# One block for the combination of routed rows, the normalising and the queries, keys and values of the second attention

## The edit

The three stages become one block, `combine_to_queries`, which works by eight groups of four tiles: as soon as the rows of a group are added, its variance is formed, its rows are normalised (now on ScalarE), turned and split, and its two query products are made, split and stored. The loads of the context, the weights and the mask are issued in the block of the routed experts. `keys_stack` is zeroed by eight DMAs from the zeroed `values_rest` and no longer by VectorE, and the mask row is written by ScalarE. The 48 copies that place the keys are issued between the stores of the queries. GpSimd adds the projection's bias to `x_sb` in eight pieces of four tiles between its gathers, no longer at once. The functions `combine`, `ContextKeys` and `context_queries` are removed. In the cut diff the declarations and the parts for keys and values, which compute as before, are left out.

```diff
@@ -1416,8 +1416,10 @@
                         sp.dma_start(stage[:, j, :].rearrange("p (c h) -> p c h", h=src.shape[2]), s).then_inc(loaded[j], 16)
 
                 load(0, True)
+                following.load(sp)
                 with sp.Fori(1, E0) as e:
                     load(e, False)
+                sp.wait_ge(following.loaded, 96)
 
             @block.gpsimd
             def _(pool):
...
+class ContextInputs:
...
+    def load(self, sp):
         sp.dma_start(self.c0[:, :, :], self.io["ctx_1024"][:, 0:P, :].rearrange("b p d -> p b d")).then_inc(self.loaded, 16)
...
+def combine_to_queries(nc, io, x_sb, ident, y_rows, slot, weight, sw, inputs, ks, vm, vt, q_hi, q_lo):
+    J, R, RQ = 2, 8, 4
+    GT, NG = 4, TT // 4
+    NU = KD * NG
...
+            @block.gpsimd
+            def _(pool):
+                def bias(g):
+                    pool.wait_ge(rows_ready, g + 1)
+                    if g == 0:
+                        pool.wait_ge(pb_loaded, 16)
+                    dst = x_sb[:, g * GT:(g + 1) * GT, :]
+                    pool.tensor_tensor(dst, dst, pb[:, :].rearrange("p (o d) -> p o d", o=1).broadcast_to([P, GT, D]), ALU.add).then_inc(biased, 1)
+                for n in range(TT * J):
+                    if n >= R:
+                        pool.wait_ge(added, n - R + 1)
+                    pool.indirect_dma_start(out=rows[:, n % R, :], out_offset=None, in_=y_rows,
+                                            in_offset=bass.IndirectOffsetOnAxis(ap=slot[:, n % J, n // J:n // J + 1].bitcast(U32), axis=0)
+                                            ).then_inc(arrived[n % R], 16)
+                    if n % 8 == 7 and n // 8 >= BIAS_LAG:
+                        bias(n // 8 - BIAS_LAG)
+                for g in range(NG - BIAS_LAG, NG):
+                    bias(g)
+                pool.wait_ge(biased, NG)
             @block.sync
             def _(sp):
                 sp.dma_start(w32[:, :, :], io["L1_xattn_q_w"].rearrange("(k p) n -> p k n", p=P)).then_inc(w_loaded, 16)
                 sp.dma_start(qb[:, :], io["L1_xattn_q_b"].rearrange("(k p) -> p k", p=P), allow_slow_non_contiguous=True).then_inc(b_loaded, 16)
                 sp.dma_start(pb[:, :], io["L1_xattn_proj_b"].rearrange("(o e) -> o e", o=1).broadcast_to([P, D])).then_inc(pb_loaded, 16)
+                sp.wait_ge(zeroed, 2)
+                for b in range(B):
+                    for h in range(2):
+                        sp.dma_start(ks[0:96, b, h * 4:(h + 1) * 4].bitcast(F32).rearrange("p q h s -> p (q h s)"),
+                                     vt[0:96].rearrange("p b g w -> p (b g w)")[:, 0:8 * S]).then_inc(ks_zeroed, 16)
+                def place(c, q, h):
+                    src = slice(q * 32 + h * HD1, q * 32 + (h + 1) * HD1)
+                    for j, half in enumerate((kh, kh, kl)):
+                        dst = slice(j * 32 + h * HD1, j * 32 + (h + 1) * HD1)
+                        sp.dma_start(ks[dst, :, c * 4 + q, h, :].bitcast(F32), half[src, c, :].bitcast(F32).rearrange("p (b s) -> p b s", b=B)).then_inc(placed, 16)
+                sp.wait_ge(kh_done, KD)
+                sp.wait_ge(kl_done, KD)
+                sp.wait_ge(ks_zeroed, 16 * 2 * B)
                 for n in range(NU):
+                    place(n // 8, n // 2 % 4, n % 2)
                     G, c = n // KD, n % KD
                     dst = (slice(c * P, (c + 1) * P), slice(G * 512, (G + 1) * 512))
                     sp.wait_ge(h_done, n + 1)
+                    sp.dma_start(q_hi[dst], qh[:, n % RQ, :].bitcast(F32)).then_inc(h_stored[n % RQ], 16)
                     sp.wait_ge(l_done, n + 1)
+                    sp.dma_start(q_lo[dst], ql[:, n % RQ, :].bitcast(F32)).then_inc(l_stored[n % RQ], 16)
+                sp.wait_ge(placed, 16 * KD * 4 * 2 * 3)
+                for i in range(RQ):
+                    sp.wait_ge(h_stored[i], 16 * (NU // RQ))
+                    sp.wait_ge(l_stored[i], 16 * (NU // RQ))
 
             @block.scalar
             def _(act):
+                def mask(b):
+                    act.activation(ks[96:97, b].rearrange("p q h s -> p (q h) s"),
+                                   inputs.m8[96:97, b * S:(b + 1) * S].rearrange("p (o s) -> p o s", o=1).broadcast_to([1, 16, S]),
+                                   ACT.Copy, scale=-BIG).then_inc(masked, 1)
...
+                def deviation(g):
+                    c = slice(g * GT, (g + 1) * GT)
+                    act.wait_ge(var_ready, g + 1)
+                    act.activation(root[:, c], ve[:, c], ACT.Sqrt).then_inc(root_done, 1)
+                def normal(g):
+                    act.wait_ge(inv_ready, g + 1)
+                    if g >= 2:
+                        act.wait_ge(turned, g - 1)
+                    for j in range(GT):
+                        t = g * GT + j
+                        ins = act.activation(xn[:, g % 2, j, :], x_sb[:, t, :], ACT.Identity, bias=shift[:, t:t + 1], scale=inv[:, t:t + 1])
+                    ins.then_inc(rows_ready, 1)
+                def high(g):
+                    act.wait_ge(turned, g + 1)
+                    if g >= 2:
+                        act.wait_ge(q_made, KD * (g - 1))
+                        act.wait_ge(x_lo, g - 1)
+                    for k in range(KD):
+                        ins = act.activation(xh[:, g % 2, k, :], bank[4 + g % 2 * 2 + k][:, :], ACT.Copy)
+                    ins.then_inc(x_hi, 1)
+                def query(n):
+                    act.wait_ge(q_made, n + 1)
+                    if n >= 2:
+                        act.wait_ge(l_done, n - 1)
+                    act.activation(qf[:, n % 2, :], bank[n % 4][:, :], ACT.Identity, bias=qbs[:, n % KD:n % KD + 1],
+                                   scale=HD1 ** -0.5).then_inc(q_full, 1)
+                    act.wait_ge(q_full, n + 1)
+                    if n >= RQ:
+                        act.wait_ge(h_stored[n % RQ], 16 * (n // RQ))
+                    act.activation(qh[:, n % RQ, :], qf[:, n % 2, :], ACT.Copy).then_inc(h_done, 1)
+                mask(0)
+                for b in range(B):
+                    copy_ctx(b)
                 act.wait_ge(w_loaded, 16)
                 act.activation(wh[:, :, :], w32[:, :, :], ACT.Copy).then_inc(w_hi, 1)
                 act.wait_ge(b_loaded, 16)
                 act.activation(qbs[:, :], qb[:, :], ACT.Copy, scale=HD1 ** -0.5).then_inc(b_scaled, 1)
                 act.wait_ge(b_scaled, 1)
+                mask(1)
+                for c in range(KD):
+                    keys(c)
+                for g in range(NG):
+                    deviation(g)
+                    normal(g)
+                    high(g)
+                    if 1 <= g <= 2:
+                        mask(g + 1)
+                    query(KD * g)
+                    query(KD * g + 1)
+                act.wait_ge(masked, B)
 
             @block.vector
             def _(dve):
+                step = Steps(dve, step_s)
+                def add(n):
+                    t, j = n // J, n % J
+                    dve.wait_ge(arrived[n % R], 16 * (n // R + 1))
+                    if j:
+                        dve.wait_ge(added, n)
+                    dve.scalar_tensor_tensor(out=x_sb[:, t, :], in0=rows[:, n % R, :], scalar=weight[:, j, t:t + 1],
+                                             in1=x_sb[:, t, :], op0=ALU.mult, op1=ALU.add).then_inc(added, 1)
+                def statistics(t):
+                    dve.wait_ge(added, J * t + 2)
+                    dve.bn_stats(stats[:, t, :], x_sb[:, t, :]).then_inc(stated, 1)
+                def variance(g):
+                    c = slice(g * GT, (g + 1) * GT)
+                    dve.wait_ge(stated, GT * (g + 1))
+                    for t in range(g * GT, (g + 1) * GT):
+                        step.done(dve.bn_aggr(mv[:, t, :], stats[:, t, :]))
+                    step.wait()
+                    dve.tensor_scalar(ve[:, c], mv[:, c, 1], EPS, None, ALU.add).then_inc(var_ready, 1)
+                def inverse(g):
+                    c = slice(g * GT, (g + 1) * GT)
+                    dve.wait_ge(var_ready, g + 1)
+                    inverse_root(None, dve, step, root_done, ve[:, c], root[:, c], inv[:, c], tmp[:, c], g + 1)
+                    dve.scalar_tensor_tensor(out=shift[:, c], in0=mv[:, c, 0], scalar=-1.0, in1=inv[:, c], op0=ALU.mult, op1=ALU.mult).then_inc(inv_ready, 1)
+                def low(g):
+                    dve.wait_ge(x_hi, g + 1)
+                    for k in range(KD):
+                        ins = dve.tensor_tensor(xl[:, g % 2, k, :], bank[4 + g % 2 * 2 + k][:, :], xh[:, g % 2, k, :].bitcast(F32), ALU.subtract)
+                    ins.then_inc(x_lo, 1)
+                def query_low(n):
                     dve.wait_ge(h_done, n + 1)
+                    if n >= RQ:
+                        dve.wait_ge(l_stored[n % RQ], 16 * (n // RQ))
```

(178 more changed lines are left out.)

125 lines of the change are left out of this document (15 added, 110 removed).

## The program it belongs to

```
x = x + _L0_ffn_ref(_layernorm(x), ...)      # routed part: two weighted expert rows added to each token
x = x + _L1_xattn_ref(_layernorm(x), ctx_1024, mask_BxS2_bk0, q_w, q_b, kv_w, kv_b, proj_w, proj_b)

def _L1_xattn_ref(x, context, context_mask, q_w, q_b, kv_w, kv_b, proj_w, proj_b):
    q = (x @ q_w + q_b).reshape(b, n, h, d)
    kv = (context @ kv_w + kv_b).reshape(b, s, 2, h, d)
    k, v = kv[:, :, 0], kv[:, :, 1]
    attn = einsum('bnhd,bshd->bhns', q, k) * scale
    attn = softmax(where(context_mask[:, None, None, :], -inf, attn))
    out = einsum('bhns,bshd->bnhd', attn, v).reshape(b, n, c)
    return out @ proj_w + proj_b
```

## The kernel as it stood

| what | value |
|---|---|
| time, median of 3 runs | 2847.83 us (2844.34 to 2849.08) |
| the profiled execution, its own time | 2853.03 us |
| its span | 2851.3 us |
| granted TensorE clock, mean of the span | 0.901 |
| busy: PE, PEld, DVE, ACT, POOL | 2272.8, 1642.3, 1913.9, 1196.8, 398.1 us |

### Profiler output for the unedited kernel

The page is one execution under the profiler, slowest core; times in us unless marked ns, Lnnn a source line. Parts: engine busy times, 40 slices in busy tenths (PEclk is TensorE's granted clock), DMA queues, the critical chain, the costliest instruction groups (busy, mean ns, idle before and its releaser), DMA issues. The chain is left out here.

```text
span 2851.3 us, 39026 instructions
## 1 busy us (share of the span) xinstructions
PE 2272.8 (80%) x13112; PEld 1642.3 (58%) x13113; DVE 1913.9 (67%) x3460; ACT 1196.8 (42%) x2869; POOL 398.1 (14%) x399
## 2 busy tenths in 40 slices
PE   5899999999999996488599799995155888831697
PEld 3555555555555553377488799994043444421586
DVE  6888887888788885865633455554566888777333
ACT  3544444444444442321022455552046777631132
POOL 0000000000000000200072322212621000013253
PEclk8999999999999998688799899997567999975699
DMA  3676676667666665300000544432524112042131
GB/s 98 146 155 148 143 156 148 139 148 153 144 151 153 141 155 120 103 1 0 0 1 1 144 131 129 128 98 67 115 97 97 35 33 44 1 163 74 56 94 59
DMA packets 129791, 283.01 MB, mean 99 GB/s; under 512 B 28392, under 2 KB 64219, under 8 KB 129644
## 3 DMA queue, kind: packets, MB, share of 16 engines
q1 hardware_dynamic: 111447, 236.32, 34.5%
q0 software_dynamic: 16464, 44.18, 6.2%
q10 hardware_dynamic: 1733, 0.64, 0.1%
HBM read 87.90 MB, written 37.09 MB: 44 GB/s over the span
## 5 line engine op out<-in xcount | busy, mean ns | idle before, releaser
L457 ACT ACTIVATE probs<-tile,neg_max 128x1178 f32<-128x1178 f32 x256 | 318.6, 1245 | 475.8 <-DVE neg_max L546 475.8
L546 DVE TENSOR_REDUCE neg_max<-tile 128x1 f32<-128x1178 f32 x256 | 351.4, 1373 | 161.3 <-PE tile L293 160.7
L333 PE MATMUL out_acc<-probsT,v_pair 128*64 128x256 f32 (+1 forms) x2560 | 385.2, 401 | 28.0 <-DMA probsT<-probs_blocks 27.9
L555 DVE STREAM_TRANSPOSE probs_blocks<-probs 128x1152 f32<-128x1152 f32 x256 | 341.8, 1335 | 0.0
L292 PE MATMUL tile<-k_high_low,q_high_twice 128*128 128x512 f32 (+1 forms) x768 | 290.4, 378 | 7.5 <-ACT probs L457 7.5
L293 PE MATMUL tile<-k_high_low,q_low 128*128 128x512 f32 (+1 forms) x768 | 251.8, 358 | 0.0
L333 PEld LDWEIGHTS out_acc<-probsT,v_pair 128*64 128x64 f32 (+1 forms) x2560 | 142.9, 136 | 163.6 <-issue 86.5
L292 PEld LDWEIGHTS tile<-k_high_low,q_high_twice 128*128 128x128 f32 x768 | 145.6, 190 | 119.5 <-issue 90.3
L2004 ACT ACTIVATE c_exps<-c_s,c_neg_max 128x154 f32<-128x154 f32 x512 | 192.7, 407 | 19.9 <-DVE c_neg_max L2051 18.2
L293 PEld LDWEIGHTS tile<-k_high_low,q_low 128*128 128x128 f32 x768 | 146.8, 191 | 23.4
L1170 PE MATMUL ex_h<-ex_x_hi,ex_w_hi 128*128 128x384 f32 (+1 forms) x512 | 159.2, 311 | 1.0 <-DVE ex_x_lo L1514 1.0
(11 more groups left out here) (441 smaller groups left out, 5511.7 us busy)
## 6 DMA issues: line engine op xcount, KB each, us to landing
probsT<-probs_blocks SPq DMA_DIRECT2D x768, 144.0 KB, 3.7
probsT<-probs_blocks SPq DMA_DIRECT2D x256, 160.0 KB, 3.0
ex_stage<-in_L_ffn_ew SPq DMA_DIRECT2D x48, 512.0 KB, 3.8
y_rows<-ex_y POOLq DMA_DIRECT2D x16, 640.0 KB, 3.2
q_stack<-q_hi SPq DMA_DIRECT2D x16, 512.0 KB, 8.9
w_stage<-in_L_ffn_W SPq DMA_DIRECT2D x16, 512.0 KB, 3.8
x_sb<-in_x SPq DMA_DIRECT2D x4, 1024.0 KB, 13.7
xn_rows<-ln_rows SPq DMA_DIRECT2D x8, 512.0 KB, 2.8
```

The lines of the kernel that those rows point to most:

```text
L333: ins = pe.matmul(outp[h * DH:(h + 1) * DH, 0:256], v[0:rows(c), (t // 4) % 2, c, h * DH:(h + 1) * DH], pT[0:rows(c), t % 2, :, c, 2 * h:2 ...
L457: act.activation(probs[:, n % PROBS, 0:KEYS], tile[(5 * t + j) % 2][:, 0:KEYS], ACT.Exp, bias=neg_max[:, t % 2, j:j + 1], accum_out=sums[: ...
L546: dve.tensor_reduce(neg_max[:, t % 2, j:j + 1], tile[(5 * t + j) % 2][:, 0:KEYS], AX.X, ALU.max, negate=True).then_inc(maxed, 1)
L555: dve.transpose(pb[:, t % 2, :, 0:KC - 1, j, :].rearrange("p b c r -> p c b r"), probs[:, n % PROBS, 0:(KC - 1) * P].rearrange("p (c b r) ...
```

## Timing with the edit

New time over old: 0.9914, so faster.

The changed kernel takes 2821.19 us (median of 4 executions, 2816.61 to 2822.84) against 2846.09 us for the kernel before (4 executions, 2843.9 to 2849.08). The ratio is 0.9914 with a 95% interval of 0.9897 to 0.993: the medians differ by 24.9 us, 0.9%.

A forecast was written before the change was run, and what follows sets the result against it. It took three blocks in a row, 178 us, to bound the kernel; grouped, 1979 + 8 x 15.5 + 8 = 2111 us against 2140 saves 29 us, leaned to 34. Likeliest time 2814 us, range 2788 to 2834.

The forecast's parts named there:

- the serial chain: In the grouped block: ScalarE finishes both queries of one group before the next root, about 15.5 us a group, nothing overlapping.
- gathers and bias alone: On GpSimd: 64 gathers need 83 us, the five bias pieces between them about 12 more, allowing an end near 2085.
- The sum: Grouped block: 1979 + 8 x 15.5 + 8 = 2111 us for the last split, against 2140 before: 29 us less.
- the first variance: Start of the grouped block: comes at about 1979 us, the additions now beginning near 1968.
- a surcharge for the first of them: First group of the block: takes some 8 us more, for the zeroing by DMA and the values.
- the last split of queries: End of the grouped block: forecast at 2111 us, against 2140 before.
- Normalising: In each group's chain: four rows normalised in 1.7 us, with the clock at its lower level.
- the one microsecond that had been added for hops between engines: In each group's chain: one us for hops, within the about 15.5 us of a group.
- The way to a slower kernel: Zeroing DMAs delay gathers; bias and VectorE waits stretch groups to 20 us: 2858 us in all; slower had chance 0.05.
- the lean: On the total gain: raised from 29 to 34 us, since part of the chain may see the full clock.
- The bias pieces: On GpSimd between the gathers: 2.2 us each, mostly falling into waits.

## Looking back

### Why the prediction held, and which of its terms were off

**The cause of the outcome.** Time falls by 24.9 us (2846.09 to 2821.19) because the stretch from the first gather to the last store of queries falls from 177.7 to 149.4 us, and more than half of that comes from working by groups, which lets combination, normalising and queries overlap. Three parts add up to the 28.3 us. With three blocks kept and only the loads, the zeroing and the mask taken off VectorE's path the stretch was 172.8 us (4.9 less). With the bias added in eight pieces as well it was 165.5 (another 7.3; in time 0.9968 of the kernel before, where the first step alone could not be seen, 0.9999). The rest, 16.1 us, is the work by groups. The split holds for steps taken in this order and rests on one profile of each kernel, which can be off by some 2 us. The work by groups gives no more because each group passes as one chain through VectorE, ScalarE and TensorE and back: ScalarE, in program order, takes the root of a group only after it has split the queries of the group before. The root is the first step of a group's normalising. In the changed kernel the roots stand 14.0 to 16.1 us apart from the second one on, and VectorE idles 3.9 to 5.7 us for each.

**The limit was named rightly.** The prediction said that the serial chain and not the gathers would set the pace, 15.5 us for a group, where gathers and bias alone would allow an end some 25 us sooner. The changed kernel without any bias still had 13.7 to 14.9 us from root to root and a stretch of 148.7 us, so the bias does not set the pace. With the next group's root and normalising ahead of the queries on ScalarE, the distance fell to 11.5 us wherever no bias lay in the group (once; with all the bias behind the gathers, five times), and the stretch to 141.5 us. So the supply of rows, which was the same, did not set it either. In time this order can't be told from the changed kernel (0.9894 and 0.9914 of before, with intervals that overlap).

**The sum came out right by two errors that cancel.** The prediction added the first variance, eight groups and a surcharge for the first of them. That put the last split of queries 147.6 us after the first gather; the trace has it at 2116.3, which is 147.9 after 1968.4. That they agree so closely is luck. The first variance was put 15.6 us after the first gather and came after 22.0. In the window from 1960 to 2000 us eight zeroing DMAs of 462 KB ran beside the gathers, whose rows landed after 8.8 us in the median and not 3.7 as before. The prediction charged this traffic to the first group and not to the rows ahead of it. With an 8.3 us memset on VectorE in their place the rows landed after 3.5 us, the first root came no later though the additions began 10 us later, the first group took 20.4 us and not 23.3, and the stretch was 143.8 us; the time can't be told from the changed kernel's (0.9908 and 0.9914 of before). Against the 6.4 us stood the groups. The first took 23.3 us, as forecast (23.5). 15.5 us was forecast for each of the others; from the second to the last root there were 6 steps in 87.9 us, 14.6 each, and the last group took 14.5 to its split. Normalising took 2.1 us and not 1.7, but the one microsecond that had been added for hops between engines did not show beside the other terms. The way to a slower kernel that the prediction named, 20 us for each group, did not come: the late rows cost the start and not every group.

**The step that failed is the one from the sum to the number.** The sum gave 29 us of gain, and the stretch gained 28.3. The prediction leaned to 34 because part of the chain might see the full clock. It hardly did: in 20 us windows of the changed kernel from 2000 to 2100 us the granted clock was 0.59 to 0.65, and the products of a late group (2065 to 2070 us) began 0.43 us apart, as they do at the lower of the two levels, 1.2 GHz. In these windows TensorE was busy for 6.9 to 11.4 us of 20. It was the kernel before that saw the full clock: from 2120 to 2140 us, where its products followed each other almost without a gap, TensorE was busy for 18.9 us, the granted clock was 0.86, and from 2125.8 us on products began 0.23 us apart. The change gave that up. The measured gain in time is 24.9 us; the prediction gave no row for the lean. One window of the changed kernel, then one of the kernel before (window, busy us of PE, PEld, DVE, ACT and POOL, clock, DMA share, GB/s):

```profile
2060.00:2080.00 20.00, 9.61 (x29) 7.36 (x30) 12.71 (x37) 7.31 (x14) 15.23 (x14) 0.59 0.60 176
...
2120.00:2140.00 20.00, 18.90 (x72) 15.01 (x70) 9.00 (x13) 16.75 (x27) 0.00 (x0) 0.86 0.87 332
```

**The start of the stretch moved too.** The first gather came at 1963.4 us before and at 1968.4 in the changed kernel's profile. In four variants of the grouped kernel with the loads in the same place it came at 1964.6 to 1966.4, and in the two with three blocks at 1963.8 and 1965.8. So in those the start lay at most 3 us later than before, and the loads in the experts' block can have cost no more than about that. Of the 5 us, 2.3 were there already before the experts' first load (1567.3 and 1569.6). One profile of each can't settle the rest.

**The bias pieces were judged rightly for this order and would be wrong for a better one.** The prediction said that they mostly fall into waits, and the changed kernel without the bias bears that out: its stretch was 0.7 us shorter, and from the second to the last root it took 3.1 us less. With the next group's root taken ahead of the queries, a piece held one step of VectorE's inverse for 2.9 us in each of four groups and took back 2.6 of the 3.1 us that the order had won there (14.6 us in the mean, 11.5 without bias in the group, 14.1 with it).

### What to carry to other kernels

When stages are fused by groups, write down the chain of one group over all engines, and look which engine's program order makes the next group begin only when this one is finished: on that engine nothing of two groups overlaps. Moving the next group's first small steps ahead of this group's last ones shortens the group (11.5 for 14.6 us here), as long as nothing else then holds the chain; here the bias did, and the time hardly moved. Work that is taken off the path by giving it to the DMA queues has a price if the path waits for DMAs there: 3.8 MB of zeroing more than doubled the landing time of the gathers (3.7 to 8.8 us), and an 8.3 us memset in its place, though on the path, gave a stretch 5.6 us shorter and a time that was no worse. And a fused kernel's gain has to be split before it is credited: some 12 of the 28 us of stretch here came without any grouping.

### What the runs showed of the hardware

In these runs an addition on GpSimd over SBUF data held a VectorE operation with two SBUF inputs until it ended, however small that operation was. 128 x 4 numbers took 0.16 us when GpSimd ran no addition, 2.89 us beside one piece of 128 x 1024 (2.38 us), 5.18 us beside two (4.66), and 14.35 us beside six in a row (13.85). In the kernel before one low part took 14 us, and not 0.69, beside one addition of 17.58 us. The Trainium skill, page "SBUF — State Buffer", section "Who interferes with whom", says that a VectorE instruction with two SBUF inputs contends with a GpSimd instruction that reads SBUF, and calls this contention an exclusive lock. The traces agree: VectorE did not run slowly, it stood until the addition's end (both at 2062.9 us beside one piece). By the recorded starts the held operation came first, at 2060.03 against 2060.52, so these rows don't show by what order the lock was given. VectorE did not get its turn between the six pieces either. The rows show no such hold on VectorE by the gathers on GpSimd, but some gathers took 1.41 to 1.48 us and not 0.95 in the changed kernel while VectorE was at its additions and low parts; the cause stays open.
